# Shared expert's output in three float16 products, one scatter for row, destination and gate, another GpSimd order

## The diff under test

The hidden activations of the shared expert are still computed in float32, now into another buffer. ScalarE copies them to float16 (high part), GpSimd subtracts to a float16 low part, the weights are split once at the start, and each float32 product of the output becomes three float16 ones. Destination and gate are put behind the row in one 832 B record, so six indirect DMAs a batch remain; a copy of the rows is made by a DMA for the second choice. On GpSimd two scatters come ahead of front_rstd 0 and the two first low parts ahead of front_rstd 1. VectorE's gate weights and ScalarE's gate exponentials move forward in the step. The routed stage reads destination and gate from the record, and the DMAs that blank unused records write parts of it.

```diff
+XP = XW + 32
-    xg_dram = nc.dram_tensor("routed_x_scratch", (E0 * CAPR + E0 * TILE, XW), F16).ap()
-    mark_dram = nc.dram_tensor("routed_mark_scratch", (E0 * CAPR + E0 * TILE, 2), F32).ap()
+    xi_dram = nc.dram_tensor("routed_x_scratch", (E0 * CAPR + E0 * TILE, XP // 2), I32).ap()
+    xg_dram = xi_dram.bitcast(F16)
-        wdown0 = sb("wdown0", [P, HS0, D])
+        wdown0 = sb("wdown0", [P, 2, HS0, D], F16)
...
+        hidden_raw = [flat_stack[:, i * N:(i + 1) * N] for i in range(HS0)]
+        hidden_hi = [gu[:, i, :].bitcast(F16)[:, 0:N] for i in range(HS0)]
+        hidden_lo = [gu[:, i, :].bitcast(F16)[:, N:2 * N] for i in range(HS0)]
...
+                    if live(r - 1):
+                        sp.wait_ge(xh_copied.sem, xh_copied.nth(r - 1))
+                    sp.dma_start(rows_out[p][:, :, 1, 0:XW], xh[p]).then_inc(xh_copied.sem, 16)
...
-                def scatter(b, p):
...
-                def mark_rows(b, p):
...
+                def hidden_low(b, first, end):
+                    for i in range(first, end):
+                        pool.wait_ge(hid_hi.sem, hid_hi.nth(b, i + 1))
+                        nc.gpsimd.tensor_tensor(hidden_lo[i], hidden_raw[i], hidden_hi[i], ALU.subtract).then_inc(hid_lo.sem, 1)
+
+                def scatter(b, p, first, end):
+                    if first == 0:
+                        prepare_scatter(b, p)
+                    for j in range(first, end):
+                        to = bass.IndirectOffsetOnAxis(ap=pos_i[p][:, j // 2, j % 2:j % 2 + 1], axis=0)
+                        nc.gpsimd.indirect_dma_start(xi_dram[:, :], to, rows_int[p][:, j // 2, j % 2, :], None).then_inc(scattered.sem, 16)
...
                 def step(b, p):
                     if live(b + 1):
                         split_rows(b + 1, 1 - p)
+                    if live(b):
+                        scatter(b, p, 0, 2)
                     if live(b + 3):
                         front_rstd(b + 3, 0)
                     if live(b):
-                        scatter(b, p)
+                        scatter(b, p, 2, 2 * NT)
                     if live(b + 3):
                         split_attention(b + 3)
+                    if live(b):
+                        hidden_low(b, 0, 2)
                     if live(b + 2):
                         front_rstd(b + 2, 1)
                     if live(b):
-                        mark_rows(b, p)
+                        hidden_low(b, 2, HS0)
                     if live(b + 2):
                         front_rstd(b + 2, 2)
...
                 def shared_out(o, t):
-                    pe.wait_ge(hid_ready.sem, hid_ready.nth(o))
+                    pe.wait_ge(hid_lo.sem, hid_lo.nth(o))
                     if live(o + 1):
                         pe.wait_ge(pos_step.sem, pos_step.nth(o + 1))
                     for j in range(HS0):
-                        last = nc.tensor.matmul(D3[:, t, 0:D], gu[:, j, cols(t)], wdown0[:, j, :],
-                                                start=j == 0, stop=j == HS0 - 1)
+                        hi, lo = hidden_hi[j][:, cols(t)], hidden_lo[j][:, cols(t)]
+                        nc.tensor.matmul(D3[:, t, 0:D], hi, wdown0[:, 0, j, :], start=j == 0, stop=False)
+                        nc.tensor.matmul(D3[:, t, 0:D], hi, wdown0[:, 1, j, :], start=False, stop=False)
+                        last = nc.tensor.matmul(D3[:, t, 0:D], lo, wdown0[:, 0, j, :], start=False, stop=j == HS0 - 1)
                     last.then_inc(out0_done.sem, 1)
...
+                def hidden_high(b, i):
+                    act.wait_ge(hid_ready.sem, hid_ready.nth(b, i + 1))
+                    nc.scalar.activation(hidden_hi[i], hidden_raw[i], ACT.Copy).then_inc(hid_hi.sem, 1)
...
                     if live(b):
                         for i in range(2, HS0):
                             shared_silu(b, i)
+                            hidden_high(b, i - 2)
+                        hidden_high(b, HS0 - 2)
+                        hidden_high(b, HS0 - 1)
                     if live(q):
                         copy_segments(q)
...
                         normalise(r, 2, h2, xn3)
+                    if live(b):
+                        gate_weights(b, p)
                     if live(l):
                         forget_scan(l)
...
-                    sp.dma_start(mark_tile[p][:], mark_dram[bass.ds(at, TILE), :].rearrange("(p k) c -> p k c", k=4)).then_inc(mark_landed[p].sem, 16)
+                    sp.dma_start(mark_tile_int[p], xi_dram[bass.ds(at, TILE), XW // 2:XW // 2 + 2].rearrange("(p k) c -> p k c", k=4)).then_inc(mark_landed[p].sem, 16)
```

More of the change, by code:

```diff
@@ L196, in tower @@
         xh0 = sb("xh0", [P, NT, XW], F16)
-        xh = [sb("xh_even", [P, NT, XW], F16), sb("xh_odd", [P, NT, XW], F16)]
+        rows_out = [sb("rows_even", [P, NT, 2, XP], F16), sb("rows_odd", [P, NT, 2, XP], F16)]
+        xh = [w[:, :, 0, 0:XW] for w in rows_out]
+        rows_int = [w[:].rearrange("p t i c -> p (t i c)").bitcast(I32).rearrange("p (t i c) -> p t i c", t=NT, i=2) for w in rows_out]
+        mark = [w[:].rearrange("p t i c -> p (t i c)").bitcast(F32).rearrange("p (t i c) -> p t i c", t=NT, i=2)[:, :, :, XW // 2:XW // 2 + 2]
+                for w in rows_out]
         ffx = sb("ffx", [P, 2, 3, N], F16)
@@ L227, in tower @@
         filled = sb("filled", [P, E0])
-        mark = [sb("mark_even", [P, NT, 2, 2]), sb("mark_odd", [P, NT, 2, 2])]
         nothing = sb("nothing", [P, 4, XW], F16)
         nobody = sb("nobody", [P, 2 * E0, 4, 2])
+        nobody_int = nobody[:].rearrange("p e k c -> p (e k c)").bitcast(I32).rearrange("p (e k c) -> p e k c", e=2 * E0, k=4)
         silu = sb("silu", [P, 2, N])
@@ L299, in tower @@
         mark_tile = [sb("mark_tile_even", [P, 4, 2]), sb("mark_tile_odd", [P, 4, 2])]
+        mark_tile_int = [w[:].rearrange("p k c -> p (k c)").bitcast(I32).rearrange("p (k c) -> p k c", k=4) for w in mark_tile]
         owner = [sb("owner_even", [P, 4], U32), sb("owner_odd", [P, 4], U32)]
@@ L374, in staged @@
         def staged(n, k):
+            if n >= EX0 and n % 2 == 0:
+                return qT[k].rearrange("p c n -> p (c n)").bitcast(F32)
             at, wide = (flat_stack, CH) if n % 2 == 0 else (flat_gu, CH) if n < EX0 else (flat_hid, XW)
@@ L414, in _ @@
             def _(pool):
+                for padded in (rows_out[0][:, :, :, XW + 4:XP], rows_out[1][:, :, :, XW + 4:XP]):
+                    nc.gpsimd.memset(padded, 0.0).then_inc(passed, 1)
                 for padded in (xs, xsT_b, qd, kd, hnT_b):
@@ L476, in tower @@
         own_ready = sig("own_ready")
-        marked = sig("marked", 2 * NT * 16)
+        xh_copied = sig("xh_copied", 16)
         blanked = sig("blanked", 4 * E0 * 16)
+        wd_split = sig("wd_split", 2)
+        hid_hi = sig("hid_hi", HS0)
+        hid_lo = sig("hid_lo", HS0)
+        hidden_raw = [flat_stack[:, i * N:(i + 1) * N] for i in range(HS0)]
+        hidden_hi = [gu[:, i, :].bitcast(F16)[:, 0:N] for i in range(HS0)]
+        hidden_lo = [gu[:, i, :].bitcast(F16)[:, N:2 * N] for i in range(HS0)]
+        flat_down0 = [wdown0[:, i].rearrange("p a n -> p (a n)") for i in range(2)]
         g_psum = sig("g_psum", HS0)
@@ L526, in transpose_rows @@
                         sp.wait_ge(fx_landed.sem, fx_landed.nth(r - 1))
-                    sp.dma_start(x16_dram[p].rearrange("(t p) c -> p t c", p=P), xh[p][:]).then_inc(xh_stored.sem, 16)
+                    sp.dma_start(x16_dram[p].rearrange("(t p) c -> p t c", p=P), xh[p]).then_inc(xh_stored.sem, 16)
+                    if live(r - 1):
+                        sp.wait_ge(xh_copied.sem, xh_copied.nth(r - 1))
+                    sp.dma_start(rows_out[p][:, :, 1, 0:XW], xh[p]).then_inc(xh_copied.sem, 16)
                     if live(r - 2):
@@ L571, in _ @@
                 load_chunk(1)
-                sp.dma_start(wdown0[:], w_down0).then_inc(s_weights.sem, 16)
+                sp.dma_start(flat_hid, w_down0.rearrange("p a n -> p (a n)")).then_inc(s_weights.sem, 16)
                 sp.dma_start(wout1[:], w_out1).then_inc(s_weights.sem, 16)
-                sp.dma_start(wdown_e[:], w_down_e).then_inc(s_weights.sem, 16)
                 step(-4, 0)
@@ L578, in _ @@
                 step(-3, 1)
+                sp.wait_ge(s_weights.sem, s_weights.nth(0, 32))
+                sp.dma_start(wdown_e[:], w_down_e).then_inc(s_weights.sem, 16)
                 load_chunk(4)
@@ L591, in _ @@
                     r = slice(E0 * CAPR + e * TILE, E0 * CAPR + (e + 1) * TILE)
-                    sp.dma_start(xg_dram[r, :].rearrange("(p k) c -> p k c", k=4), nothing[:]).then_inc(blanked.sem, 16)
-                    sp.dma_start(mark_dram[r, :].rearrange("(p k) c -> p k c", k=4), nobody[:, E0 + e]).then_inc(blanked.sem, 16)
+                    sp.dma_start(xg_dram[r, 0:XW].rearrange("(p k) c -> p k c", k=4), nothing[:]).then_inc(blanked.sem, 16)
```

(42 more changed lines are left out.)

## The computation

```python
h = _L0_tok_ref(x)                                   # segment attention, 375 tokens of 192
h = h + _L0_attn_ref(_layernorm(h), ...)             # gated linear attention
# _L0_ffn_ref on _layernorm(h):
gates, idx = top_k(softmax(x @ router_w), 2)         # two of 8 experts, gates normalised
routed = ...                                         # gates * (silu(x@w_gate)*(x@w_up)) @ w_down
shared = silu(x @ ws_gate) * (x @ ws_up) @ ws_down   # hidden width 768
alpha = sigmoid(x @ sg_w + sg_b)
h = h + alpha * shared + (1 - alpha) * routed
# then attention with 12 heads and a feed-forward part with gelu (second layer)
```

## Where the time went without the edit

| what | value |
|---|---|
| median of three runs | 2820.2 us |
| profiled execution, its own time | 2818.38 us |
| its span | 2816.6 us |
| granted TensorE clock, mean | 0.941 |
| PE / DVE / ACT / POOL busy, whole span | 2417.3 / 1995.3 / 1378.2 / 1374.3 us |
| PE busy in 400 to 900 us (front, clock 1.00) | 496.06 of 500 us |
| DVE / ACT / POOL busy there | 409.86 / 198.40 / 353.15 us |
| from one route to the next (602.58 to 631.55 us) | 28.97 us |

### Profiler output for the unedited kernel

The page is one execution under the profiler, slowest core; times in us unless marked ns, Lnnn a source line. Parts: engine busy times, 40 slices in busy tenths (PEclk is TensorE's granted clock), DMA queues, the critical chain, the costliest instruction groups (busy, mean ns, idle before and its releaser), DMA issues. The chain is left out here.

```text
span 2816.6 us, 61887 instructions
## 1 busy us (share of the span) xinstructions
PE 2417.3 (86%) x16840; PEld 1548.0 (55%) x16841; DVE 1995.3 (71%) x5613; ACT 1378.2 (49%) x2800; POOL 1374.3 (49%) x2193
## 2 busy tenths in 40 slices
PE   4699999999999967999900179999999999999998
PEld 3578887878888745777600024444444444444444
DVE  4678888888888732333358478888888888888883
ACT  2333333333433312444323147676666667676664
POOL 1466767777676744666657423333333333333321
PEclk9899999999999988999955579999999999999999
DMA  4354343443334324555468222222222222222210
GB/s 141 96 135 105 96 102 103 100 105 101 105 96 102 92 72 128 136 129 137 120 213 279 90 74 75 76 76 74 73 76 76 74 77 73 77 77 77 76 50 18
DMA packets 389597, 280.49 MB, mean 100 GB/s; under 512 B 205248, under 2 KB 350688, under 8 KB 389408
## 3 DMA queue, kind: packets, MB, share of 16 engines
q1 hardware_dynamic: 363424, 238.63, 32.0%
q0 software_dynamic: 26112, 41.13, 4.5%
HBM read 105.46 MB, written 133.27 MB: 85 GB/s over the span
## 5 line engine op out<-in xcount | busy, mean ns | idle before, releaser
L2122 ACT ACTIVATE big<-ps,cst 128x384 int32<-128x384 f32 x1152 | 602.6, 577 | 220.5 <-PE ps L1933 218.1
L2230 DVE TENSOR_REDUCE negmax<-ps 128x1 f32<-128x384 f32 x1152 | 580.7, 545 | 139.8 <-PE ps L1911 135.4
L348 PE MATMUL ps<-ffx,wa_hi 128*128 128x384 f16 x1152 | 379.1, 330 | 7.5 <-DVE h L1165 5.2
L1947 PE MATMUL ps<-big 128*32 128x384 f32 x2304 | 246.8, 500 | 0.5 <-ACT big L2122 0.4
L938 ACT ACTIVATE silu<-ps 128x384 f32<-128x384 f32 x192 | 94.1, 490 | 264.1 <-PE ps L348 263.8
L810 PE MATMUL ps<-wdown,gu 128*128 128x192 f32 x1152 | 203.7, 328 | 1.8 <-DVE pos_odd L1136 1.1
L1454 DVE TENSOR_TENSOR gu<-ps,stacks 128x512 f32<-128x512 f32 x56 | 58.8, 1049 | 198.7 <-PE ps L1331 198.7
L348 PEld LDWEIGHTS ps<-ffx,wa_hi 128*128 128x128 f16 x1152 | 112.7, 98 | 147.6 <-issue 82.5
L810 PEld LDWEIGHTS ps<-wdown,gu 128*128 128x128 f32 x1152 | 189.8, 191 | 2.4 <-issue 1.2
L348 PE MATMUL ps<-ffx,wb_hi 128*128 128x384 f16 x576 | 188.8, 328 | 0.0
L348 PE MATMUL ps<-ffx,wb_lo 128*128 128x384 f16 x576 | 188.8, 328 | 0.0
(11 more groups left out here) (356 smaller groups left out, 6277.2 us busy)
## 6 DMA issues: line engine op xcount, KB each, us to landing
big<-routed_y_scratch SPq DMA_DIRECT2D x32, 576.0 KB, 5.0
h_scratch<-h SPq DMA_DIRECT2D x48, 288.0 KB, 4.7
x16a_scratch<-xh SPq DMA_DIRECT2D x32, 288.0 KB, 2.3
h2r<-h_scratch SPq DMA_DIRECT2D x32, 288.0 KB, 4.8
base_scratch<-h SPq DMA_DIRECT2D x32, 288.0 KB
big<-base_scratch SPq DMA_DIRECT2D x32, 288.0 KB, 3.0
h_even<-h_scratch SPq DMA_DIRECT2D x32, 288.0 KB, 2.7
parts_scratch<-decay SPq DMA_DIRECT2D x96, 96.0 KB, 1.8
```

The lines of the kernel that those rows point to most:

```text
L348: last = nc.tensor.matmul(out_, w, a, start=i == 0, stop=i == len(terms) - 1)
L1947: last = nc.tensor.matmul(ct[k * 32:k * 32 + 32], v1[par_][m][:, at:at + 2 * DH], pT[(4 * s + k) % 12].bitcast(F32), start=m == 0, stop=m ...
L2122: nc.scalar.activation(pT[n % 12], T[n % 2], ACT.Relu, scale=LOG2E * BITS, bias=cst[:, K_QSC:K_QSC + 1]).then_inc(p_ready.sem, 1)
L2230: nc.vector.tensor_reduce(negmax[:, s % NT, h % 2, h // 2:h // 2 + 1], S[n % 2], AX.X, ALU.max, negate=True).then_inc(max_ready.sem, 1)
```

## On the chip

The kernel now needs 5.5% more time.

The kernel after takes 2975.07 us (2974.25 to 2977.1), before 2820.44 us (2818.34 to 2822.02): ratio 1.0549, 95% interval 1.0533 to 1.0566. It is slower by 155 us; 36 were forecast, and the range ended at 2885.

A forecast was written before the change was run, and what follows sets the result against it. TensorE's order and GpSimd's chain to rstd 1 were taken as nearly tight; 1.2 and 0.7 us more, 0.5 back, made the step 30.4 us: 43 us, with a few for routing taken as 36, so 2856 us, range 2785 to 2885.

The forecast's parts named there:

- TensorE's saving: Shared outputs on TensorE: float16 products in place of float32 passes save 1.4 us a batch, 43 us over 31 steps.
- The loop: Front step through GpSimd's row split, rstd 1, VectorE's normalising and TensorE's order: 30.4 us instead of 29.0.
- A last term: Whole kernel: the loop counts at somewhat less than its full price of 43 us, giving 36 us in all.
- Rstd 1 coming late: GpSimd from row split to rstd 1: mark update and two subtractions join, about 18.2 us instead of 17.0, 1.2 more.
- Gate weights and scatter: GpSimd's chain: the scatter fills the 1.9 us wait ahead of rstd 0; VectorE's gate weights got no term.
- The last hidden part through ScalarE: ScalarE's copy of it ahead of the segment copy: 0.7 us more before TensorE's segment scores.
- The routed stage: Smaller packets for destination and gate there, and the blanking, may cost a few us.
- The strongest way to the other side: GpSimd's chain has slack or subtractions come early; TensorE's 1.4 us a batch is won: 2777 us; faster 0.31.

## Afterwards

### Why the prediction was wrong

The direction was right and the size was not: 36 us were forecast and 155 measured. Point by point:

**TensorE's saving.** 1.4 us a step was forecast from float16 products that start every 0.083 us. Measured: one of three shared outputs takes 1.48 us instead of 1.95. Right. None of it reached the time: with float16 products and no subtractions the kernel took 2858.57 us, with the float32 product put back 2854.2.

**The loop, and the step that failed.** The prediction added up one loop: GpSimd from its row split to rstd 1, VectorE's normalising with rstd 1, TensorE's order behind it, and VectorE's work up to the next row split. It made this loop 30.4 us instead of 29.0. The path was well chosen: in the kernel after GpSimd works from the row split to rstd 1 with no idle time but that of its DMA issues, and VectorE waits 0.30 us for rstd 1. But one turn took 34.3 us (row splits at 602.51 and 636.79 us). From the row split to rstd 1 it took 18.8 us, where 17.0 were before (16.9 by the two times that the prediction gives) and 18.2 forecast. The part from rstd 1 to the end of the normalising took 2.8 us instead of 1.0, and the part from there to the next row split 12.7 instead of 11.0, where 0.2 more were forecast. What failed is that the normalising was carried over at its old length, with nothing for the subtractions that would run beside it, and TensorE's work behind it at its old clock. A last term, taking the loop at somewhat less than its full price of 43 us, had no row behind it.

**Rstd 1 coming late: worth little by itself.** Putting rstd 1 ahead of all six subtractions changed nothing: 2982 us against 2975. GpSimd's chain from row split to rstd 1 was then 1.3 us shorter (605.89 to 623.40 us), but VectorE, whose own order had reached this point only 0.3 us before rstd 1, was now slowed ahead of the normalising too.

**The main cause: GpSimd's subtractions beside VectorE's normalising.** The durations were carried over from the kernel before, each engine's as if nothing ran beside it. Three normalising instructions of VectorE, whose result TensorE waits for, ran beside GpSimd's subtractions and took 964 ns each instead of 373 (medians), 1.8 us more a step. With the subtractions left out the kernel took 2858.57 us, so they cost 117 of the 155 us. With all six kept, but behind rstd 1 and held back until VectorE had normalised, it took 2888.14 us, and in the same order without the hold 2982.32. So some 90 us of the loss come from their running side by side, with the low clock that follows from it, and some 30 us from the subtractions being there at all. The trace of the kernel before had a sign of this. Its GpSimd rows for 400 to 900 us (busy, mean ns of one) show one form of cast at two places:

```profile
L609 POOL CAST xh<-xn 128x384 f16<-128x384 f32 x18 | 9.2, 513 | 0.1
...
L623 POOL CAST xh_odd<-xn 128x384 f16<-128x384 f32 x9 | 7.4, 827 | 17.9 <-DVE xn L1009 17.9
```

The second, 314 ns longer, began while VectorE's scan was running (617.78 to 618.73 us; the cast at 618.22). In the kernel after no scan stood beside that cast, and it took 504 ns, while the scan, now beside GpSimd's next subtraction, took 1338 ns on the mean instead of 949 (1.68 us in every other step).

The Trainium skill, "SBUF — State Buffer", section "Who interferes with whom", says that GpSimd and VectorE share one pair of SBUF ports, that a VectorE tensor_scalar can enter a mode that takes this pair, and that whoever comes first holds it while "the other fully blocks". For VectorE the trace agrees: 964 ns is its 373 ns and a wait inside a neighbouring subtraction of 914 ns. For GpSimd it shows no such wait: its subtractions beside the normalising took 0.89 us each (2.67 us for three), and so did the two ahead of them (1.78 us), so here VectorE alone paid. The same section says that a VectorE instruction with two SBUF inputs contends with a GpSimd instruction that reads SBUF; the scan with its two SBUF inputs, 949 to 1338 ns, agrees. The statistics of the same rows, one SBUF input, stayed at 349 ns in both kernels, though in the kernel after they too ran beside subtractions of GpSimd's (at 617.06 and 616.93 us).

**TensorE's clock: left out too.** TensorE's wait for the normalised rows grew from 0.2 to about 2.6 us a step, and behind it TensorE was granted 1.2 GHz instead of 2.4 for some 3 us. Filling that wait with 14 products whose result is thrown away brought the clock back to 1.00 and the time down by 46 us, to 2929.11. These 46 us are a consequence of the wait and lie within the 117: without the subtractions the clock stayed at 1.00 too. The Trainium skill, "TensorE: Matmul & The Clock Gate", section "What's actually happening", tells of the same two levels and that activity sets which is granted; the trace agrees.

**Gate weights and scatter.** The prediction gave the scatter a place in GpSimd's chain, and VectorE's gate weights, which move ahead of its scan, no term at all. With the float32 output put back and the scatter half of the change kept, the kernel took 2854.2 us, some 30 us over the kernel before. VectorE's gate weights, 1.3 us of small instructions, had come ahead of the scan on which the scaled queries and keys hang, and pushed the scan beside GpSimd's row split; TensorE waited 0.93 us a step for the queries. With the gate weights behind queries and scan it took 2843.19 us: 11 of these 30 us came back, and 0.6 us a step turned into a wait for the keys. The step is then 29.9 us against 29.0, so the last 20 us or so lie in the steps, and that wait is 0.6 of their 0.9 us; what the scatter itself holds was not tried. Also not tried was the kernel before with its gate weights untouched and float16 products added.

**The last hidden part through ScalarE.** It goes through ScalarE's copy ahead of the segment copy, and 0.7 us a step was forecast for that; TensorE's wait for the segment copy was 0.3 us.

**The routed stage.** A few us were allowed for smaller packets; its products span 324.7 us against 324.5. Nothing was lost there.

**The strongest way to the other side** was that GpSimd's chain had more slack than read and TensorE's saving would be won. In the kernel after the chain had no slack. And with slack in it, without any subtraction, the saving was not won: VectorE then waited next to nothing for rstd 1 (0.9 us in 400 to 900 us), but TensorE still waited 2.6 us a step, mostly for VectorE.

### What to carry to other kernels

- Before work is moved to GpSimd, look at what VectorE does at that time: subtractions that GpSimd had room for made three VectorE instructions on the critical path 2.6 times as long. The same instruction form with two different mean times in the trace of before is a sign of such a conflict, and can be read before anything is changed.
- If the work has to be there, hold it back with a wait until the critical VectorE instructions are done; here that gave some 90 us for 0.55 us a step of new waiting.
- A saving on a fully busy engine is worth only the distance to the next chain. Here two chains met within 0.3 us at the normalising, so shortening one of them gave nothing, and 1.3 us of small instructions moved forward on VectorE made TensorE wait 0.93 us a step.

### What the runs showed of the hardware

- A wait can cost by what follows it and not only by its length: waits of up to 1.6 us for the queries left the granted clock at 1.00, the one of 2.4 us brought 1.2 GHz for some 3 us, starting 2 us after TensorE had resumed.
- Products with no use but to fill that wait, 2.3 us a step, made the kernel 46 us faster.
- A conflict can hit either side. In the kernel before GpSimd's cast went from 513 to 827 ns beside the scan; in the kernel after the scan went from 949 to 1338 ns and GpSimd's subtraction of the row split from 916 to 1504 ns on the even buffer.
- An indirect DMA of 832 B a row takes GpSimd 1024 to 1077 ns, one of 768 B 986 ns and one of 8 B 983 to 985 ns: it is the issue that costs, not the bytes. With six fewer of them and no subtractions GpSimd was busy 15.2 us a step instead of 20.5.
